# First attention of an eight-layer kernel: engine programs written out, value products issued together, value sums of four heads gathered, residual on GpSimd

## The chip, the cores and the metric

The kernel runs on one core of a Trainium2 chip (trn2). The metric is the device time of one execution in microseconds; three executions of the kernel before were timed and their median counts. Besides, one execution was recorded by the profiler; the durations in this document come from that one.

## The reference, cut to what matters

The program is a chain of four attentions and four feed-forward layers on x, 64 x 64 x 256 in float32, each added to x after a layer norm. Only the first attention is touched by the change:

```python
def _L0_xattn_ref(qkv, y):
    N_HEADS = 16
    bs, width, length = qkv.shape
    ch = width // N_HEADS
    q = qkv.reshape(bs * N_HEADS, ch, length)
    k = v = y.reshape(bs * N_HEADS, ch, -1)
    scale = 1.0 / math.sqrt(math.sqrt(ch))
    weight = jnp.einsum('bct,bcs->bts', q * scale, k * scale)
    weight = jax.nn.softmax(weight.astype(jnp.float32), axis=-1)
    a = jnp.einsum('bts,bcs->bct', weight, v)
    return a.reshape(bs, -1, length)
...
x = x + _L0_xattn_ref(_layernorm(x, axis=-1), ctx_2048)
x = x + _L0_ffn_ref(_layernorm(x, axis=-1), L0_ffn_A, L0_ffn_Bw, L0_ffn_Wg)
```

A head is four channels of 256 positions; there are 1024 heads, and the 256 positions attend to the 256 positions of the context.

## The kernel before, in words

`layer0_attention` works on 32 tiles of 128 rows (32 heads each). A tile is 4 groups (g) of 8 head steps (i); a head step treats four heads, one of each group, side by side in the array. The stage takes the first 960 of the 3698.6 us of the span.

Per head step TensorE issues four energy passes (`pass_e`, L547, two matmuls each, into two PSUM tiles `ps_e` in turn), two passes for the row maxima of the tile two ahead (`pass_a`, L537, into two PSUM tiles `ps_a`), and the value products of the head step before (`values`, L561): for each half c of the context four matmuls with a weight of 5 columns, four channels and a one that gives the denominator. The trace holds two records for each of these float32 matmuls, so 8 records are one half and 16 a whole head step. Energies are the product of bfloat16 parts of k and q (three parts each, made by the `split` functions), and the negated row maximum goes in as two more rows of the weights' depth, so that the exponential needs no further input. Twice in a tile TensorE transposes: `turn_m` (L528, maxima of the next tile) and `turn_v` (L519, values of the next tile).

ScalarE takes the four exponentials of a head step (`exps`, L629, 128 x 512 each) and, four times in a tile, copies two head steps of value sums from PSUM into `raw` (`take_o`, L635), besides two small copies (L619, L623). An energy pass waits until the exponential two passes before it is done; the first exponential of a head step waits for the value products that read the same `pr` tile.

VectorE reduces the maxima (L675, 16 in a tile), splits them into two bfloat16 parts at the end of a tile (L681, L682), and spreads the residual of a tile three back over the last five head steps: a reciprocal (L696), a product (L698), a sum (L691), and the statistics for the next layer norm (L700 to L702). GpSimd splits k and q of later tiles in a loop of six iterations, one for four tiles (L492; L237 to L240, L500, L501). SyncE sends `raw` to DRAM with eight transfers a tile (L438, L439), loads numerators and denominators back in the row layout of x (L442, L443), loads the parts of q and k (L414, L417) and the rows of maxima (L430).

The order of the work is written out by hand: every engine has its own program, and semaphores join them. TensorE and ScalarE run a loop of seven iterations over four tiles (`Fori(0, LOOP)`) and then the last four tiles as straight code; in the loop body most waits go by a register, in the straight code by constants. The loop body ends with the value products of its last head step, so nothing of the pipeline is carried over the loop's edge. In one head step TensorE's order is, with E for an energy pass, A for a maxima pass and V for four value products: E0 A0 E1 V E2 A1 E3 V.

```python
                        for g in range(G):
                            pass_e(t, r, s, i, g)
                            if g % 2 == 0 and ahead:
                                pass_a(t + AHEAD, r2, s2, i, g // 2)
                            if g % 2 == 1 and i:
                                values(t, u, i - 1, g // 2)
```

Of the kernel before, what the change touches and what calls it, by code (L numbers as in the profile page):

```python
# [13 lines left out]
ALU = mybir.AluOpType  # L14
# [3 lines left out]
P = 128  # L18
# [188 lines left out]
def layer0_attention(nc, env, x_in, ctx_in):  # L207
# [8 lines left out]
    W = D  # L216
    HT = P // CH
# [5 lines left out]
    with Stage(env, "l0a") as st:  # L223
# [7 lines left out]
        v5 = [st.sb(f"v5{u}", [P, 2, HT, CH + 1]) for u in range(2)]  # L231
# [23 lines left out]
        with Stage(env, "l0p") as sp_:  # L255
# [12 lines left out]
            with nc.Block() as block:  # L268
# [5 lines left out]
                def _(sp):  # L274
# [16 lines left out]
                    sp.wait_ge(made, 8)  # L291
# [21 lines left out]
                def _(pool):  # L313
# [4 lines left out]
                    for u in range(2):  # L318
                        nc.gpsimd.memset(v5[u][:, :, :, CH:CH + 1], 1.0).then_inc(made, 1)
# [8 lines left out]
                    pool.wait_ge(made, 8)  # L328
# [44 lines left out]
        raw = [st.sb(f"raw{u}", [P, I, W]) for u in range(2)]  # L373
# [5 lines left out]
        o_num = [st.dram(f"o_num{u}", [HT, CH, W]) for u in range(2)]  # L379
        o_den = [st.dram(f"o_den{u}", [HT, 1, W]) for u in range(2)]  # L380
# [19 lines left out]
        v_turned, v_ready, res_done = st.sem("v_turned"), st.sem("v_ready"), st.sem("res_done")  # L400
        steps = st.sem("steps")
        NQK, NM, NO, ND = 16 * 3 * G, 16 * G, 16 * 2 * G, 16 * 2
# [3 lines left out]
        with nc.Block() as block:  # L406
            @block.sync
            def _(sp):
# [23 lines left out]
                def out(t, h, u):  # L432

                    at(sp, o_free, 4 * t + 5)
                    at(sp, nd_loaded[u], ND * h + 1)
                    for g in range(G):
                        heads = slice(I * g, I * g + I)
                        sp.dma_start(o_num[u][heads].rearrange("i c w -> c i w"), raw[u][ROWS * g:ROWS * g + CH]).then_inc(o_stored[u], 16)  # L438
                        sp.dma_start(o_den[u][heads].rearrange("i o w -> o i w"), raw[u][ROWS * g + CH:ROWS * g + CH + 1]).then_inc(o_stored[u], 16)  # L439
                    at(sp, o_stored[u], NO * h + NO + 1, alone=True)  # L440
                    at(sp, res_done, t + 1)
                    sp.dma_start(num[u][:], o_num[u].rearrange("h c w -> (h c) w")).then_inc(nd_loaded[u], 16)  # L442
                    sp.dma_start(den[u][:], o_den[u].to_broadcast([HT, CH, W])).then_inc(nd_loaded[u], 16)  # L443
# [43 lines left out]
            def _(pool):  # L487
                prepare(pool, env)
                pool.sem_inc(k_stored, 1)
                pool.sem_inc(q_stored, 1)  # L490
                c = Chain(pool, p_steps)
                with pool.Fori(0, AFTER) as r:  # L492
# [14 lines left out]
            def _(pe):  # L507
# [43 lines left out]
                def values(t, u, i, c):  # L551
# [4 lines left out]
                    if i % 2 == 0 and c == 0:  # L556
                        at(pe, o_free, 4 * t + i // 2 + 1)
# [2822 lines left out]
```

## Time and profile before

| What | us |
|---|---|
| three timed runs | 3701.2, 3701.35, 3704.7 |
| their median | 3701.35 |
| profiled execution, span | 3698.6 |
| first attention in it, until its last VectorE operation | 958.4 |
| TensorE busy over the whole span | 3026.3 (82%) |
| VectorE busy | 2118.0 (57%) |
| ScalarE busy | 1587.1 (43%) |
| GpSimd busy | 623.8 (17%) |

The profiled execution's own time, as the program is timed, is its span and the some 2.6 us at its two ends that the lowest timed run (3701.2) has over it. The shares are means over eight stages with different limits; the first attention must be read by itself.

### The profile page before, as it was taken

What the parts mean: (1) busy time and instruction counts of PE and PEld (TensorE: products, weight loads), DVE (VectorE), ACT (ScalarE), POOL (GpSimd) and SP (SyncE); (2) the same over time, 40 slices, a digit from 0 to 9 for tenths busy, and PEclk for the clock granted to TensorE, in tenths of its full rate; (3) what the DMA queues carried; (4) which work ended last, traced back from release to release, by engine and by line L of the source; (5) the groups of instructions that cost most, each with busy time, mean ns of one, the idle gap of its engine ahead of it and who ended that gap; (6) DMA issues with size and microseconds to landing.
All of it is one profiled execution on the core that took longest, in us unless ns stands there. A gap on an engine that the chain in (4) does not pass through costs nothing. (4 is left out here: it accounts for less than half of the span.)

```text
span 3698.6 us, 74718 instructions
## 1 busy us (share of the span) xinstructions
PE 3026.3 (82%) x22307; PEld 2223.6 (60%) x22339; DVE 2118.0 (57%) x5013; ACT 1587.1 (43%) x3405; POOL 623.8 (17%) x609
## 2 busy tenths in 40 slices
PE   2999999999688477379986756968639999999999
PEld 0333333433476433156754545857529999999999
DVE  7888888887364378742155450164555555555554
ACT  1787877878422233132323323513333333333332
POOL 4011110100001166521031041075220000000000
PEclk9999999999899799669997577988869999999999
DMA  5123233131501100031113013431130000000000
GB/s 184 34 92 98 90 94 95 55 93 42 171 20 30 32 24 20 4 133 48 57 50 123 0 66 113 140 91 56 46 103 1 6 6 6 0 6 6 6 6 6
DMA packets 219439, 208.09 MB, mean 56 GB/s; under 512 B 43843, under 2 KB 199136, under 8 KB 219126
## 3 DMA queue, kind: packets, MB, share of 16 engines
q1 hardware_dynamic: 210038, 180.62, 15.9%
q0 software_dynamic: 9216, 25.12, 2.0%
q8 instruction: 102, 1.67, 0.2%
q14 instruction: 83, 0.68, 0.1%
HBM read 130.17 MB, written 79.04 MB: 57 GB/s over the span
## 5 line engine op out<-in xcount | busy, mean ns | idle before, releaser
L675 DVE TENSOR_REDUCE l0a_mx<-l0a_ps_a 128x4 f32<-128x1024 f32 x512 | 610.6, 1219 | 137.3 <-PE l0a_ps_a L537 118.5
L629 ACT ACTIVATE l0a_pr<-l0a_ps_e 128x512 f32<-128x512 f32 x1024 | 601.1, 597 | 132.4 <-PE l0a_ps_e L547 110.1
L547 PE MATMUL l0a_ps_e<-l0a_q,l0a_k 128*128 128x256 bf16 x2048 | 401.3, 280 | 33.1 <-issue 22.7
L3328 DVE SCALAR_TENSOR_TENSOR l3f_sg<-l3f_sg,l3f_wt,l3f_ps_u 128x96 f32<-128x96 f32 x1024 | 252.9, 308 | 303.9 <-ACT l3f_sg L920 303.9
L547 PEld LDWEIGHTS l0a_ps_e<-l0a_q,l0a_k 128*128 128x128 bf16 x2048 | 161.6, 99 | 357.6 <-ACT l0a_pr L629 202.7
L920 ACT ACTIVATE l3f_sg<-l3f_ps_g 128x384 f32<-128x384 f32 x256 | 125.9, 492 | 568.5 <-PE l3f_ps_u L833 568.1
L537 PE MATMUL l0a_ps_a<-l0a_k,l0a_q 128*128 128x512 bf16 x1024 | 323.8, 400 | 10.0 <-DVE l0a_mx L675 8.5
L561 PE MATMUL l0a_ps_o<-l0a_pr,l0a_v 128*5 128x256 f32 x4096 | 316.0, 382 | 2.4 <-ACT l0a_raw L635 0.7
L833 PE MATMUL l3f_ps_g<-l3e_gate,l3f_xt 128*128 128x384 f32 x1536 | 315.9, 340 | 0.0
L833 PE MATMUL l3f_ps_u<-l3e_up,l3f_xt 128*128 128x384 f32 x1536 | 309.4, 335 | 0.0
L833 PE MATMUL l3f_ps_y<-l3e_down,l3f_ht 128*128 128x256 f32 x1536 | 306.0, 295 | 1.2 <-DVEq L985 1.2
L833 PEld LDWEIGHTS l3f_ps_u<-l3e_up,l3f_xt 128*128 128x128 f32 x1536 | 271.2, 188 | 0.0
L833 PEld LDWEIGHTS l3f_ps_g<-l3e_gate,l3f_xt 128*128 128x128 f32 x1536 | 258.0, 189 | 0.0
L833 PEld LDWEIGHTS l3f_ps_y<-l3e_down,l3f_ht 128*128 128x128 f32 x1536 | 234.9, 190 | 1.6 <-issue 1.6
L833 PE MATMUL l3f_ps_y<-l3e_down,l3f_hl 128*128 128x256 f32 x768 | 216.4, 282 | 0.0
L984 DVE TENSOR_TENSOR l3f_hl<-l3f_ps_t,l3f_ht 128x384 fp32r<-128x384 f32 x256 | 142.8, 558 | 75.6 <-DVE l3f_sg L3328 65.3
L833 PEld LDWEIGHTS l3f_ps_y<-l3e_down,l3f_hl 128*128 128x128 f32 x768 | 144.4, 188 | 0.0
L537 PEld LDWEIGHTS l0a_ps_a<-l0a_k,l0a_q 128*128 128x128 bf16 x1024 | 99.4, 100 | 50.3 <-DVE l0a_mx L675 35.9
L561 PEld LDWEIGHTS l0a_ps_o<-l0a_pr,l0a_v 128*5 128x5 f32 x4096 | 58.4, 85 | 114.0 <-issue 103.4
L861 PE MATMUL l3f_ps_t<-ident,l3f_sg 128*128 128x128 f32 x768 | 125.5, 272 | 0.3 <-DVEq L973 0.3
L926 ACT ACTIVATE l3f_ht<-l3f_ps_t 128x384 fp32r<-128x384 f32 x256 | 124.3, 486 | 1.3 <-PE l3f_ps_t L861 1.3
L1981 POOL TENSOR_TENSOR l1m_qx<-l1m_xc,l1x_blk 128x1024 f32<-128x1024 f32 x64 | 121.6, 1921 | 2.8 <-ACT l1m_xc L1183 2.8
(535 smaller groups left out, 5279.9 us busy)
## 6 DMA issues: line engine op xcount, KB each, us to landing
l0a_q<-l0a_qs SPq DMA_DIRECT2D x128, 96.0 KB
l0a_k<-l0a_ks SPq DMA_DIRECT2D x128, 96.0 KB
slots_in<-zero SPq DMA_DIRECT2D x1, 10240.0 KB, 33.0
l2e_xi<-slots_in SPq DMA_DIRECT2D x80, 128.0 KB, 2.0
slots_out<-l2e_yo SPq DMA_DIRECT2D x80, 128.0 KB, 1.7
l3w_raw<-l_grouped SPq DMA_DIRECT2D x16, 384.0 KB, 3.8
wbuf<-in_L_ffn_W_dram SPq DMA_DIRECT2D x4, 1408.0 KB, 12.4
l0a_ks<-l0a_kp SPq DMA_DIRECT2D x6, 768.0 KB, 3.3
```

The source lines that it names most:

```text
L537: ins = nc.tensor.matmul(ps_a[gp][:, c], q_sb[s][:, i, c * P:(c + 1) * P], k_sb[s][:, 2 * gp:2 * gp + 2, i, :], start=True, stop=True)
L547: ins = nc.tensor.matmul(ps_e[g % 2][:, c, :], k_sb[s][:, g, i, c * P:(c + 1) * P], q_sb[s][:, i, :], start=True, stop=True)
L561: ins = nc.tensor.matmul(ps_o[ROWS * g:ROWS * g + CH + 1, i % 2, :], v5[u][:, c, I * g + i, :], pr[(i % 2) * G + g][:, c, :], start=(c == ...
L629: nc.scalar.activation(pr[(i % 2) * G + g][:], ps_e[g % 2][:], ACT.Exp).then_inc(e_done, 1)
L675: nc.vector.tensor_reduce(mx[:, :, 2 * gp:2 * gp + 2, i], ps_a[gp][:], AX.X, ALU.max).then_inc(a_free, 1)
L833: ins = nc.tensor.matmul(bank, left, right, start=(first and n == 0), stop=(last and n == len(factors) - 1))
L861: ins = nc.tensor.transpose(ps_t[g % 2][:, j * P:(j + 1) * P], hm[g % 2][:, j * P:(j + 1) * P], env.ident[:])
L920: nc.scalar.activation(sg[g % 2][:], ps_g[g % 2][:, 0:W], ACT.Silu).then_inc(sems.sg_ready, 1)
L926: nc.scalar.activation(ht[g % 2][0][:], ps_t[g % 2][:, 0:W].rearrange("p (c n) -> p c n", c=CH), ACT.Copy).then_inc(sems.ht_ready, 1)
L984: c.link(nc.vector.tensor_tensor(hl[:].rearrange("p c n -> p (c n)"), ps_t[g % 2][:, 0:W], as_f32(ht[g % 2][0]), ALU.subtract))
L1981: nc.gpsimd.tensor_tensor(qx[u][:, c], tl.xc[k % 4][:, c:c + 1, :].to_broadcast([P, HC, P]), blk[:].rearrange("p (h o) -> p h o", o=1).to_ ...
L3328: c.step(nc.vector.scalar_tensor_tensor(h[:, cols], sg[:, cols], w.wt[u][:, k:k + 1], ps[:, cols], ALU.mult, ALU.mult))
```

## The change

Five things change in `layer0_attention`, and nothing outside it.

1. TensorE's and ScalarE's loops are written out over all 32 tiles, with constant waits throughout. VectorE, GpSimd and SyncE keep their loops.
2. All value products of a head step are issued behind the fourth energy pass: E0 A0 E1 E2 A1 E3 V V.
3. Each value weight becomes a slice of 20 columns out of a band of 35 that is zero but for the five columns of before; the slice is shifted by five with each head step, so four head steps add up in one PSUM block of 20 rows. `ps_o` then holds a whole tile; `take_o` runs once a tile, behind the first exponential of head step 1 of the next one, in place of four times, and `out` sends four transfers in place of eight. GpSimd sets the whole band to zero in the prologue and the ones after it.
4. The product and the sum of the residual go to GpSimd, which waits for VectorE's reciprocal of that tile; GpSimd does them between its own pieces of splitting.
5. VectorE takes the maxima of four tiles ahead of its loop (three before); the reciprocal comes at head step 5 (at 3 before), the statistics at 6 and 7, of the tile four back.

```diff
     W = D
+    PACK = 4
+    CELL = CH + 1
+    LEAD = (PACK - 1) * CELL
+    BAND = LEAD + PACK * CELL
...
-        v5 = [st.sb(f"v5{u}", [P, 2, HT, CH + 1]) for u in range(2)]
+        v5 = [st.sb(f"v5{u}", [P, 2, HT, BAND]) for u in range(2)]
...
                     for u in range(2):
-                        nc.gpsimd.memset(v5[u][:, :, :, CH:CH + 1], 1.0).then_inc(made, 1)
+                        nc.gpsimd.memset(v5[u][:], 0.0).then_inc(made, 1)
+                    pool.wait_ge(made, 8)
+                    for u in range(2):
+                        nc.gpsimd.memset(v5[u][:, :, :, LEAD + CH:LEAD + CELL], 1.0).then_inc(made, 1)
...
-                    at(sp, o_free, 4 * t + 5)
+                    at(sp, o_free, t + 2)
                     at(sp, nd_loaded[u], ND * h + 1)
                     for g in range(G):
-                        heads = slice(I * g, I * g + I)
-                        sp.dma_start(o_num[u][heads].rearrange("i c w -> c i w"), raw[u][ROWS * g:ROWS * g + CH]).then_inc(o_stored[u], 16)
-                        sp.dma_start(o_den[u][heads].rearrange("i o w -> o i w"), raw[u][ROWS * g + CH:ROWS * g + CH + 1]).then_inc(o_stored[u], 16)
+                        heads = o_rows[u][I * g:I * g + I]
+                        sp.dma_start(heads.rearrange("(k j) c w -> (j c) k w", k=2), raw[u][ROWS * g:ROWS * g + PACK * CELL]).then_inc(o_stored[u], 16)
...
+                def residual(t, h, u):
+                    at(pool, den_inverted, t + 1)
+                    xt = flat(env.x[:, bass.ds(t, 1), :])
+                    c.link(nc.gpsimd.tensor_tensor(num[u][:], num[u][:], den[u][:], ALU.mult))
+                    c.link(nc.gpsimd.tensor_tensor(xt, xt, num[u][:], ALU.add))
+                    pool.sem_inc(res_done, 1)
+
                 with pool.Fori(0, AFTER) as r:
...
                     split(nc.gpsimd, c, kf, kp)
+                    residual(QUAD * r, 2 * r, 0)
...
                     c.link(nc.gpsimd.tensor_tensor(qf[:], qf[:], nmr, ALU.add))
+                    residual(QUAD * r + 1, 2 * r, 1)
                     split(nc.gpsimd, c, qf, qp)
                     pool.sem_inc(parts_ready, 1)
+                    residual(QUAD * r + 2, 2 * r + 1, 0)
+                    residual(QUAD * r + 3, 2 * r + 1, 1)
                     c.close()
...
+                    j = i % PACK
+                    band = slice(LEAD - CELL * j, LEAD - CELL * j + PACK * CELL)
                     for g in range(G):
-                        ins = nc.tensor.matmul(ps_o[ROWS * g:ROWS * g + CH + 1, i % 2, :], v5[u][:, c, I * g + i, :],
-                                               pr[(i % 2) * G + g][:, c, :], start=(c == 0), stop=(c == 1), skip_group_check=True)
+                        ins = nc.tensor.matmul(ps_o[ROWS * g:ROWS * g + PACK * CELL, i // PACK, :], v5[u][:, c, I * g + i, band],
+                                               pr[(i % 2) * G + g][:, c, :], start=(j == 0 and c == 0), stop=(j == PACK - 1 and c == 1),
+                                               skip_group_check=True)
...
+                for t in range(NT):
+                    r, s, u = t // QUAD, t % QUAD, t % 2
                     for i in range(I):
...
-                            if g % 2 == 1 and i:
-                                values(t, u, i - 1, g // 2)
-                            elif g % 2 == 1 and s:
-                                values(t - 1, 1 - u, I - 1, g // 2)
...
+                            if g == G - 1:
+                                values_of_head_before(t, i)
...
-                with act.Fori(0, LOOP) as r:
-                    for s in range(QUAD):
-                        body(r, s)
...
+                        for g in range(G):
+                            exps(t, i, g)
+                            if t and i == 1 and g == 0:
+                                take_o(t - 1)
...
-                for t in range(AHEAD + 1):
+                for t in range(AHEAD + 2):
                     maxima(t, t % 2)
+                invert(0, 0, 0)
...
-                        maxima(t + AHEAD, (1 + s) % 2, between=residual(t - 1, 2 * r + s // 2, s % 2))
+                        maxima(QUAD * r + s + 2 * AHEAD, s % 2,
+                               between=[lambda: invert(QUAD * r + s + 1, h, (s + 1) % 2)] + stats(QUAD * r + s))
```

Three places show what the diff moves on the engines. The first is TensorE, one head step in the loop (`l0a_ps_e` energies, `l0a_ps_a` maxima, `l0a_ps_o` value sums); before, from the first maxima pass on:

```order
L537 MATMUL l0a_ps_a<-l0a_k,l0a_q 128x512 x2
L31 REGISTER_ALU
L547 MATMUL l0a_ps_e<-l0a_q,l0a_k 128x256 x2
L31 REGISTER_ALU
L561 MATMUL l0a_ps_o<-l0a_pr,l0a_v 5x256 x4
L31 REGISTER_ALU
L547 MATMUL l0a_ps_e<-l0a_q,l0a_k 128x256 x2
L31 REGISTER_ALU
L537 MATMUL l0a_ps_a<-l0a_k,l0a_q 128x512 x2
L31 REGISTER_ALU
L547 MATMUL l0a_ps_e<-l0a_q,l0a_k 128x256 x2
L561 MATMUL l0a_ps_o<-l0a_pr,l0a_v 5x256 x4
```

and in the change, a whole head step:

```order
L569 MATMUL l0a_ps_e<-l0a_q,l0a_k 128x256 x2
L559 MATMUL l0a_ps_a<-l0a_k,l0a_q 128x512 x2
L569 MATMUL l0a_ps_e<-l0a_q,l0a_k 128x256 x4
L559 MATMUL l0a_ps_a<-l0a_k,l0a_q 128x512 x2
L569 MATMUL l0a_ps_e<-l0a_q,l0a_k 128x256 x2
L584 MATMUL l0a_ps_o<-l0a_pr,l0a_v 20x256 x8
```

The four value products that stood between E1 and E2 (5 rows of result, now 20) are now behind E3 with the other four, and the register instructions are gone; E1 and E2 follow each other and show as one row of four.

The second place is ScalarE around a copy of value sums, before:

```order
L635 ACTIVATE l0a_raw<-l0a_ps_o 128x512 [waits l0a_av_done]
L31 ISA [waits l0a_av_done]
L629 ACTIVATE l0a_pr<-l0a_ps_e 128x512 [waits l0a_e_ready]
L31 REGISTER_ALU
L629 ACTIVATE l0a_pr<-l0a_ps_e 128x512 [waits l0a_e_ready]
L31 REGISTER_ALU
L629 ACTIVATE l0a_pr<-l0a_ps_e 128x512 [waits l0a_e_ready]
L31 REGISTER_ALU
L629 ACTIVATE l0a_pr<-l0a_ps_e 128x512 [waits l0a_e_ready]
```

and in the change, from the last exponentials of a tile to the copy that belongs to it and on:

```order
L646 ACTIVATE l0a_pr<-l0a_ps_e 128x512 [waits l0a_e_ready,l0a_av_done]
L646 ACTIVATE l0a_pr<-l0a_ps_e 128x512 [waits l0a_e_ready] x3
L646 ACTIVATE l0a_pr<-l0a_ps_e 128x512 [waits l0a_e_ready,l0a_av_done]
L651 ACTIVATE l0a_raw<-l0a_ps_o 128x512 [waits l0a_av_done,l0a_o_stored1]
L646 ACTIVATE l0a_pr<-l0a_ps_e 128x512 [waits l0a_e_ready] x3
L646 ACTIVATE l0a_pr<-l0a_ps_e 128x512 [waits l0a_e_ready,l0a_av_done]
L646 ACTIVATE l0a_pr<-l0a_ps_e 128x512 [waits l0a_e_ready] x3
```

The wait for the value products (`l0a_av_done`) was an instruction of its own ahead of the first exponential in the loop; now that exponential holds both waits itself. The copy has moved from between two head steps to behind the first exponential of a head step.

The third place is GpSimd's loop, before, the part on q:

```order
L500 TENSOR_TENSOR l0a_qf<-x_res,rstd 128x1024
L501 REGISTER_ALU
L501 TENSOR_TENSOR l0a_qf<-l0a_qf,nmr 128x1024
L237 CAST l0a_qp<-l0a_qf 128x1024
L238 TENSOR_TENSOR l0a_qf<-l0a_qf,l0a_qp 128x1024
L239 CAST l0a_qp<-l0a_qf 128x1024
L240 TENSOR_TENSOR l0a_qp<-l0a_qf,l0a_qp 128x1024
```

and in the change, from the second residual of an iteration on:

```order
L503 TENSOR_TENSOR l0a_num<-l0a_num,l0a_den 128x256
L504 ISA
L504 TENSOR_TENSOR x_res<-x_res,l0a_num 128x256
L241 CAST l0a_qp<-l0a_qf 128x1024
L242 TENSOR_TENSOR l0a_qf<-l0a_qf,l0a_qp 128x1024
L243 CAST l0a_qp<-l0a_qf 128x1024
L244 TENSOR_TENSOR l0a_qp<-l0a_qf,l0a_qp 128x1024
L31 REGISTER_ALU
L503 TENSOR_TENSOR l0a_num<-l0a_num,l0a_den 128x256
L504 ISA
L504 TENSOR_TENSOR x_res<-x_res,l0a_num 128x256
```

Products and sums of the residual (`l0a_num`, `x_res`) now stand ahead of the split of q and behind it, the last of them just ahead of the loop's edge and so of the next iteration's split of k.

## Rows read from the trace of the kernel before

**Rows 1.** Windows: busy us of PE, PEld, DVE, ACT, POOL, then granted clock

```profile
100.00:200.00 100.00, 97.30 (x875) 39.81 (x874) 87.90 (x90) 82.00 (x146) 0.00 (x0) 1.00 0.15 42
```

**Rows 2.** Timeline (start, duration, operation) of TensorE, one head step

```profile
504.46 0.39 PE L547 MATMUL l0a_ps_e<-l0a_q,l0a_k 128*128 128x256 bf16 x2
...
505.12 0.38 PE L547 MATMUL l0a_ps_e<-l0a_q,l0a_k 128*128 128x256 bf16 x2
505.44 0.62 PE L561 MATMUL l0a_ps_o<-l0a_pr,l0a_v 128*5 128x256 f32 x8
505.99 0.39 PE L547 MATMUL l0a_ps_e<-l0a_q,l0a_k 128*128 128x256 bf16 x2
...
507.51 0.39 PE L547 MATMUL l0a_ps_e<-l0a_q,l0a_k 128*128 128x256 bf16 x2
```

**Rows 3.** Timeline of ScalarE, exponentials of the head step from 507.51

```profile
507.94 1.25 ACT L629 ACTIVATE l0a_pr<-l0a_ps_e 128x512 f32<-128x512 f32 x2 [0.28 <-PE l0a_ps_e L547]
```

**Rows 4.** Timeline of TensorE, starts of tiles 0, 29, 30; last head step

```profile
103.41 0.38 PE L547 MATMUL l0a_ps_e<-l0a_q,l0a_k 128*128 128x256 bf16 x2
...
878.19 0.39 PE L547 MATMUL l0a_ps_e<-l0a_q,l0a_k 128*128 128x256 bf16 x2
...
903.01 0.61 PE L547 MATMUL l0a_ps_e<-l0a_q,l0a_k 128*128 128x256 bf16 x4
...
941.74 0.61 PE L547 MATMUL l0a_ps_e<-l0a_q,l0a_k 128*128 128x256 bf16 x4
```

**Rows 5.** Timelines of TensorE, then ScalarE, first loop edge

```profile
208.35 0.39 PE L547 MATMUL l0a_ps_e<-l0a_q,l0a_k 128*128 128x256 bf16 x2 [3.90 <-issue]
...
209.08 1.28 ACT L629 ACT_TABLE_LOAD   x1 [3.97 <-issue]
```

**Rows 6.** Timelines of TensorE, then ScalarE, first head step of tile 28

```profile
855.33 0.39 PE L547 MATMUL l0a_ps_e<-l0a_q,l0a_k 128*128 128x256 bf16 x2 [0.23 <-ACT l0a_pr L629]
...
855.99 0.81 PE L547 MATMUL l0a_ps_e<-l0a_q,l0a_k 128*128 128x256 bf16 x4
...
854.68 3.40 ACT L629 ACTIVATE l0a_pr<-l0a_ps_e 128x512 f32<-128x512 f32 x6
```

**Rows 7.** Timelines of TensorE, then ScalarE, in the straight code

```profile
859.45 0.39 PE L547 MATMUL l0a_ps_e<-l0a_q,l0a_k 128*128 128x256 bf16 x2
...
859.94 1.19 ACT L629 ACTIVATE l0a_pr<-l0a_ps_e 128x512 f32<-128x512 f32 x2 [0.33 <-PE l0a_ps_e L547]
```

**Rows 8.** Timeline of TensorE, the last value products, 16 in one row

```profile
944.64 1.05 PE L561 MATMUL l0a_ps_o<-l0a_pr,l0a_v 128*5 128x256 f32 x16 [0.20 <-ACT l0a_pr L629]
```

**Rows 9.** By line (ns min/median/max): weight loads of 5 and 32 columns

```profile
L561 PEld LDWEIGHTS l0a_ps_o<-l0a_pr,l0a_v x4096: 82/86/90, 107.9 to 945.1; 128*5 128x5 f32 x196
...
L1819 PEld LDWEIGHTS l1g_ps_g<-l1g_xc,l1g_wq x512: 106/110/178, 1167.7 to 1245.6; 128*32 128x32 f32 x171
```

**Rows 10.** By line: a GpSimd product of 128 x 256 elsewhere

```profile
L2846 POOL TENSOR_TENSOR l3x_w_all<-l3x_w_all,l3x_gamma x32: 722/727/735, 2521.1 to 2588.9; 128x256 f32 x28, 128x256 f32<-128x256 f32 x4
```

**Rows 11.** Timelines of VectorE, GpSimd, TensorE where the first two meet

```profile
551.94 1.72 DVE L698 TENSOR_TENSOR l0a_num<-l0a_num,l0a_den 128x256 f32<-128x256 f32 x1
...
551.25 2.13 POOL L240 TENSOR_TENSOR l0a_qp<-l0a_qf,l0a_qp 128x1024 bf16<-128x1024 f32 x1
...
554.85 0.61 PE L537 MATMUL l0a_ps_a<-l0a_k,l0a_q 128*128 128x512 bf16 x2 [0.52 <-DVE l0a_mx L675]
```

**Rows 12.** By line: the product of the residual on VectorE

```profile
L698 DVE TENSOR_TENSOR l0a_num<-l0a_num,l0a_den x32: 412/415/1960, 145.5 to 956.5; 128x256 f32<-128x256 f32 x32
```

**Rows 13.** Timelines of VectorE and GpSimd in the prologue

```profile
13.51 11.08 DVE L183 TENSOR_SCALAR tv<-mv 128x8 f32<-128x8 f32 x1
...
14.15 10.41 POOL L327 MEMSET l0a_k<- 128x4096 uint32 x3
```

**Rows 14.** Timeline of SyncE, first and last transfer of the last tile

```profile
946.38 0.25 SPq L438 DMA_DIRECT2D l0a_o_num<-l0a_raw  x1
...
949.00 0.28 SPq L439 DMA_DIRECT2D l0a_o_den<-l0a_raw  x1
```

More of the change, by code:

```diff
@@ L372, in layer0_attention @@
         pr = [st.sb(f"pr{k}", [P, 2, W]) for k in range(2 * G)]
-        raw = [st.sb(f"raw{u}", [P, I, W]) for u in range(2)]
+        raw = [st.sb(f"raw{u}", [P, 2, W]) for u in range(2)]
         mx = st.sb("mx", [P, 2, G, I])
@@ L378, in layer0_attention @@
         den = [st.sb(f"den{u}", [P, W]) for u in range(2)]
[L379 to L380 removed]
+        o_rows = [st.dram(f"o_rows{u}", [HT, CELL, W]) for u in range(2)]
         ps_a = [st.ps(f"ps_a{k}", [P, 2, 2, W]) for k in range(2)]
@@ L501, in _ @@
                     c.link(nc.gpsimd.tensor_tensor(qf[:], qf[:], nmr, ALU.add))
+                    residual(QUAD * r + 1, 2 * r, 1)
                     split(nc.gpsimd, c, qf, qp)
                     pool.sem_inc(parts_ready, 1)
+                    residual(QUAD * r + 2, 2 * r + 1, 0)
+                    residual(QUAD * r + 3, 2 * r + 1, 1)
                     c.close()
+                for t in range(QUAD * AFTER, NT):
+                    residual(t, t // 2, t % 2)
+                c.close()
             @block.tensor
@@ L572, in _, with values_of_head_before @@
                         turn_m(0, 0, 1)
-                def body(r, s):
-                    t, u = QUAD * r + s, s % 2
-                    s2, r2 = (s + AHEAD) % QUAD, r + (s + AHEAD) // QUAD
-                    last = isinstance(r, int)
-                    ahead = not last or s + AHEAD < QUAD
+                def values_of_head_before(t, i):
+                    n = I * t + i - 1
+                    if n >= 0:
+                        for c in range(2):
+                            values(n // I, n // I % 2, n % I, c)
+                for t in range(NT):
+                    r, s, u = t // QUAD, t % QUAD, t % 2
                     for i in range(I):
@@ L662, in _ @@
+                        if i == 5 and t + 1 < NT:
+                            take_v(t + 1, (t + 1) % 2)
+                take_o(NT - 1)
             @block.vector
@@ L708, in _ @@
                     for s in range(QUAD):
-                        t = QUAD * r + 1 + s
-                        maxima(t + AHEAD, (1 + s) % 2, between=residual(t - 1, 2 * r + s // 2, s % 2))
+                        h = 2 * r + (s + 1) // 2
+                        maxima(QUAD * r + s + 2 * AHEAD, s % 2,
+                               between=[lambda: invert(QUAD * r + s + 1, h, (s + 1) % 2)] + stats(QUAD * r + s))
                         c.close()
-                t = QUAD * LOOP + 1
-                maxima(t + AHEAD, t % 2, between=residual(t - 1, (t - 1) // 2, (t - 1) % 2))
-                for n in range(t, NT):
-                    for step in residual(n, n // 2, n % 2):
+                for n in range(QUAD * LOOP, NT):
+                    if n + 1 < NT:
+                        invert(n + 1, (n + 1) // 2, (n + 1) % 2)
+                    for step in stats(n):
                         c.join()
```

95 lines of the change are left out of this document (35 added, 60 removed).

## Prediction

> **What bounds the kernel now.** I read the windows view first, for the engine that sets the pace; then the timelines of TensorE and ScalarE within one head step, for the wait that ends last there; then the starts of the tiles, for what the loop itself costs; and last the places where VectorE meets GpSimd. In the stretch from 100 to 200 us TensorE is busy 97.30 of 100 us at a granted clock of 1.00, VectorE 87.90 and ScalarE 82.00 [rows 1]. TensorE sets the pace in the steady state, though with little room under the two others. A head step lasts 3.05 us from E0 at 504.46 to E0 at 507.51: E1 follows E0 by 0.66, the value products follow E1 by 0.32, and the next energy pass follows them by 0.55; the second half repeats this [rows 2]. A tile lasts 24.82 us (878.19 to 903.01) [rows 4], which is eight head steps and two turns.
>
> That pace is not kept at the loop's edges. The 29 tiles from 103.41 to 878.19 took 774.78 us [rows 4]; 29 at 24.82 would be 719.8. The missing 55.0 us lie at the six jumps back: at the first, the energy pass at 208.35 comes after 3.90 us of idling that no releaser ends, and ScalarE then loads its function table again for 1.28 us [rows 5]. Nine microseconds for each jump, six jumps.
>
> **The written-out programs: minus 55.0.** TensorE and ScalarE have no jump any more, so this falls away with the table loads. What could replace it is fetching of straight code; tiles 28 to 31 are straight already and tile 29 keeps the 24.82 [rows 4], so I charge nothing. VectorE's and GpSimd's loops keep their jumps, which before fell partly under TensorE's own pauses; they go into the range.
>
> **The order within a head step: plus 12.** With the value products behind E3, E2 comes right behind E1, and E2 needs the first exponential (X0) done, since two PSUM tiles alternate. The trace has one such step: at the start of tile 28, where no value products are due. There X0 starts at 854.68, E2 at 855.33, having waited 0.23 for it, and E3 at 855.99 [rows 6]: 0.65 and 0.66. X0 itself starts 0.43 behind E0 in the loop (507.51 to 507.94) [rows 2, 3], but 0.49 in the straight code (859.45 to 859.94) [rows 7], where it carries both waits itself, as every head step's X0 will. Sixteen records of value products take 1.05 [rows 8], eight 0.62 [rows 2], so the next E0 comes 0.55 + 0.43 = 0.98 behind their start. The new step is 0.49 + 0.65 + 0.66 + 0.32 + 0.98 = 3.10, against 3.05. Over 240 head steps (30 tiles) that is +12. TensorE's own work would be less: with E2 0.22 behind E1 it is 0.88 + 0.66 + 0.32 + 0.98 = 2.84, and 0.26 is now waiting for ScalarE. So the bound moves from TensorE to the round trip energy, exponential, energy; the 0.1 us saved twice a step by fewer changes between wide and narrow products is eaten there.
>
> The Trainium skill (TensorEngine Tiling (Array Packing), section Key Properties) says that a change of tiling mode drains TensorE, so that issuing the value products together should save one drain in and one out in each head step. The trace agrees that a change costs (0.32 from E1 to the narrow products); by the rule alone the head step would be the 2.84, the first rival below.
>
> **Narrow weights of 20 columns: plus 5.** A load of 32 columns takes 110 ns, of 5 columns 86 [rows 9], so one of 20 some 0.013 us more. Most loads lie beside the product before; I take 0.02 for each of 256 head steps. Ends: 0 (all hidden) and 0.05, four groups one after another, +13.
>
> **One copy of value sums in place of four: plus 13.** Three copies a tile go, which cost nothing before because TensorE, not ScalarE, set the pace. The fourth stands between X0 and X1 of head step 1. Exponentials in a row come 0.54 apart ((3.40 − 1.25)/4) [rows 3, 6], and the copy has their shape; X1 goes from 1.03 to 1.57 behind E0, E3 from 1.80 to 2.22: +0.42, 31 times.
>
> **Tiles 30 and 31, without maxima passes: plus 6.** Now 15 head steps take 38.73 us, 2.58 each (903.01 to 941.74) [rows 4]. After: X0 at 0.49, X1 at 1.03, E3 at 1.68, value products at 2.00, next E0 at 2.98. That is +0.40, 16 times.
>
> **The residual on GpSimd: plus 9, ends 0 and 29.** VectorE loses a product and a sum a tile, GpSimd gains two of 0.73 [rows 10]; neither sets the pace by its sum. The place matters. VectorE's product at 551.94 took 1.72, until just behind the end of GpSimd's operation at 551.25 + 2.13 [rows 11]; the same product's median is 0.415 [rows 12]. VectorE is 1.3 late there, and TensorE's maxima pass at 554.85 waits 0.52 for it [rows 11], so 0.6 to 0.8 is hidden. The change starts GpSimd's work from VectorE's reciprocal at head step 5: 1.5 us of residual, then, in three of four tiles, pieces of the split. Two head steps later, with GpSimd in the midst of these, VectorE reaches its statistics' copy and the split of the maxima (a one-input and a two-input operation), which before ran clear of GpSimd. How the three behave there no row shows. Ends: no wait beyond what is hidden (0), or a whole 2.13 less some 0.5, which is 1.6 in each of 18 tiles (3 of 4, six iterations), +29. I take a wait of half an operation's length, 1.1 to 1.2, less 0.65: 0.5 in 18 tiles, nearer the lower end, as the waiting product of rows 11 cost TensorE 0.52.
>
> **Prologue: plus 4; tail: minus 1.** GpSimd's three fills of 4096 took 10.41, 3.47 each [rows 13], so the two bands (2240) cost 1.9 each, and the ones behind them 0.2 more. VectorE's first statistics operation at 13.51 lasts until GpSimd's last fill ends (24.6) [rows 13]; the whole prologue hangs on it, so +4 (lower end 0, if GpSimd has slack there). Tail: eight transfers go out from 946.38 to 949.00, 0.37 apart [rows 14]; four fewer save 1.5, and two GpSimd operations at 0.73 for two at some 0.42 [rows 10, 12] give back 0.6.
>
> **Sum.** −55 + 12 + 5 + 13 + 6 + 9 + 4 − 1 = −7. The profiled execution's span is 3698.6 and would be 3691.6; with some 2.7 us at its ends this stands to the median of 3701.35 as 3694.
>
> **Rivals.** (a) *The joint issue pays.* If exponentials answer sooner than rows 6 and 7 show, the step approaches 2.84: 0.26 less in 240 steps, −62, about 3632. For it: ScalarE is idle for part of each step (82.00 of 100) [rows 1]. Against: the one step in that order waited 0.23 for the exponential [rows 6]. 0.08. A milder form is that step and edges are as summed and the lower ends hold elsewhere (lock, weights and prologue at 0): −25, 3676. 0.16.
> (b) *GpSimd locks VectorE at the tiles' ends*, and the kernel is slower. VectorE's copy, then each half of the split of the maxima, waits for one GpSimd operation after another; the maxima pass of the next tile's second head step waits behind that. At 1.6 in 18 tiles the sum is +13, 3714; with two operations waited out (3.8 net) it is +52, 3753. It decides once a tile loses over 1.3 us net, (9 + 14.4)/18. For it: the one-input operation at 13.51 was held for 11 us by fills [rows 13]. Against: one wait of 1.3 cost 0.52 [rows 11], and the first of these GpSimd operations may be over by then. 0.17.
> The Trainium skill (SBUF — State Buffer, section Who interferes with whom) says that the two engines share one pair of ports under an exclusive lock, held for a whole instruction by whoever issues first, and that a reduction on this chip never takes part. Rows 11 and 13 agree with the lock. By it the operations at the tile's end would each block, the higher figures of this rival.
> (c) *The edges come back.* The straight code has to be brought in as well; if each former jump leaves a third of its 9.2 us behind, 18 us return and the time is 3712; at a tenth it is 3700, no change. For it: VectorE's loop still jumps, and TensorE's pause no longer hides that. Against: tile 29 [rows 4]. 0.09, mostly for no change.
>
> **How the numbers follow.** The forecast, the sum with its terms about as taken, has 0.50. A measurement of this kernel can tell some 0.2% (7.4 us) from no change, and the sum of −7 lies on that line: I give 0.22 of its 0.50 to faster and 0.28 to the same. With (a) that is 0.46 faster; (c) adds 0.08 to the same, 0.36; (b) and the rest of (c) make 0.18 slower. The range goes from 3680, which leaves out the full form of (a) and a little of its milder form, to 3711, which leaves out the upper half of (b).
>
> **What would show it.** In the profile after: no TensorE pause of several us at every fourth tile and no table load in the stage; head steps of 3.10 with E2 waiting some 0.25 for an exponential; +0.4 in head step 1 of each tile; last two tiles' steps near 2.98; VectorE's short operations at tile ends longer than before where they meet GpSimd, and maxima passes that wait for maxima behind them; the prologue's end 4 us later. A head step under 3.0 proves (a); maxima passes waiting over 1.3 us in most tiles prove (b); TensorE pauses without a releaser prove (c).

## The result, and the profile after

The change took 3680.94 us (median of 4 runs, 3680.18 to 3681.71) against 3701.27 (4 runs beside it): 20.3 us less, a ratio of 0.9942 (95% interval 0.9930 to 0.9954). The range, which ends at 3680, held it by a microsecond, and that is luck: the forecast of 7 us less was a third of what came.

The windows view of the change comes first (columns as in [rows 1]), then the timeline of TensorE (a head step, then the starts of tiles 0, 29 and 30 and of the last head step), then that of ScalarE:

```profile
500.00:600.00 100.00, 95.45 (x884) 43.57 (x884) 84.65 (x85) 73.94 (x136) 20.15 (x17) 1.00 0.30 94
```

```profile
517.02 0.39 PE L569 MATMUL l0a_ps_e<-l0a_q,l0a_k 128*128 128x256 bf16 x2
...
517.68 0.87 PE L569 MATMUL l0a_ps_e<-l0a_q,l0a_k 128*128 128x256 bf16 x4
518.39 0.59 PE L559 MATMUL l0a_ps_a<-l0a_k,l0a_q 128*128 128x512 bf16 x2
518.82 0.38 PE L569 MATMUL l0a_ps_e<-l0a_q,l0a_k 128*128 128x256 bf16 x2
519.13 1.06 PE L584 MATMUL l0a_ps_o<-l0a_pr,l0a_v 128*20 128x256 f32 x16
520.13 0.39 PE L569 MATMUL l0a_ps_e<-l0a_q,l0a_k 128*128 128x256 bf16 x2
...
105.67 0.38 PE L569 MATMUL l0a_ps_e<-l0a_q,l0a_k 128*128 128x256 bf16 x2
...
856.10 0.39 PE L569 MATMUL l0a_ps_e<-l0a_q,l0a_k 128*128 128x256 bf16 x2
...
881.78 0.61 PE L569 MATMUL l0a_ps_e<-l0a_q,l0a_k 128*128 128x256 bf16 x4
...
927.43 0.61 PE L569 MATMUL l0a_ps_e<-l0a_q,l0a_k 128*128 128x256 bf16 x4
```

```profile
517.51 2.33 ACT L646 ACTIVATE l0a_pr<-l0a_ps_e 128x512 f32<-128x512 f32 x4 [0.78 <-PE l0a_ps_e L569]
```

A regular head step is 3.11 us (517.02 to 520.13), against 3.05 in [rows 2]: the first exponential X0 starts at 517.51, 0.49 behind E0; the value products come 0.31 behind E3, and the next E0 1.00 behind them. A tile is 25.68 (856.10 to 881.78) against 24.82 in [rows 4], and still 30 tiles, from 105.67 to 881.78, take 776.1 us against 799.6: no tile has a pause without a releaser, and the table load of [rows 5] occurs once behind the first E0.

Two terms bring new waits. The first is the copy of value sums (TensorE, then ScalarE):

```profile
525.36 0.39 PE L569 MATMUL l0a_ps_e<-l0a_q,l0a_k 128*128 128x256 bf16 x2 [0.15 <-ACT l0a_pr L646]
...
523.73 0.60 ACT L646 ACTIVATE l0a_pr<-l0a_ps_e 128x512 f32<-128x512 f32 x1 [0.78 <-PE l0a_ps_e L569]
524.22 0.59 ACT L651 ACTIVATE l0a_raw<-l0a_ps_o 128x512 f32<-128x512 f32 x1
524.70 1.68 ACT L646 ACTIVATE l0a_pr<-l0a_ps_e 128x512 f32<-128x512 f32 x3
```

The second is a tile's end, where VectorE meets GpSimd (VectorE, GpSimd, TensorE, and the copy in ScalarE's timeline):

```profile
546.39 0.97 DVE L701 COPY mv<-st 128x2 f32 x1
547.28 0.18 DVE L685 TENSOR_SCALAR l0a_mhl<-l0a_mx 128x64 bf16<-128x64 f32 x1
547.50 1.02 DVE L686 SCALAR_TENSOR_TENSOR l0a_mhl<-l0a_mx,l0a_mhl 128x64 bf16<-128x64 f32 x1
...
545.21 2.13 POOL L242 TENSOR_TENSOR l0a_kf<-l0a_kf,l0a_kp 128x1024 f32<-128x1024 f32 x1
547.40 1.04 POOL L243 CAST l0a_kp<-l0a_kf 128x1024 bf16<-128x1024 f32 x1
...
550.15 0.60 PE L559 MATMUL l0a_ps_a<-l0a_k,l0a_q 128*128 128x512 bf16 x2 [0.84 <-DVE l0a_mx L679]
...
549.90 0.59 ACT L651 ACTIVATE l0a_raw<-l0a_ps_o 128x512 f32<-128x512 f32 x1
551.01 1.73 ACT L646 ACTIVATE l0a_pr<-l0a_ps_e 128x512 f32<-128x512 f32 x3 [0.52 <-PE l0a_ps_e L569]
```

The copy at 524.22 holds up the next exponential, and E3 waits 0.15 for it (525.36); head step 1 has 3.43 in place of 3.11. VectorE's copy lasts 0.97 in place of 0.17, until GpSimd's operation from 545.21 ends (547.34), and the second half of the split 1.02 in place of 0.23, until the one from 547.40 ends (548.44): together VectorE is 1.6 late, and the maxima pass at 550.15 waits 0.84. The one-input operation at 547.28 met the seam between two of GpSimd's operations (547.34 to 547.40) and took 0.18. In this tile the copy (549.90) costs nothing: it runs while TensorE waits, and the next exponential (551.01) waits for TensorE and not for the copy.

The prologue (VectorE, then GpSimd) and the tail (SyncE, then VectorE) answer to [rows 13] and [rows 14]:

```profile
13.51 0.43 DVE L183 TENSOR_SCALAR tv<-mv 128x8 f32<-128x8 f32 x1
...
16.79 1.30 DVE L188 TENSOR_TENSOR ts<-rstd 128x8 f32<-128x8 f32 x1
18.13 0.17 DVE L189 TENSOR_TENSOR ts<-ts,tv 128x8 f32<-128x8 f32 x1
18.33 10.12 DVE L190 TENSOR_SCALAR ts<-ts 128x8 f32<-128x8 f32 x1
...
18.02 10.40 POOL L334 MEMSET l0a_k<- 128x4096 uint32 x3
...
932.06 1.43 SPq L445 DMA_DIRECT2D l0a_o_rows<-l0a_raw  x4
934.70 0.52 SPq L448 DMA_DIRECT2D l0a_num<-l0a_o_rows  x1
...
941.89 0.17 DVE L701 COPY mv<-st 128x2 f32<-128x2 f32 x1
```

Before, SyncE's load of the last numerators stood here:

```profile
951.81 0.34 SPq L442 DMA_DIRECT2D l0a_num<-l0a_o_num  x1
```

### The profile page after: what moved, and what is told of

Same layout as the page of the kernel before. It is cut to its first block and busy times, and to the rows that moved or that the text cites. A ratio compares the mean times of both kernels' runs of the same rounds, so it can differ in the third digit from the quotient of the medians.

```text
span 3679.7 us, 71850 instructions
## 1 busy us (share of the span) xinstructions
PE 2989.5 (81%) x22307; PEld 2246.5 (61%) x22339; DVE 2097.6 (57%) x4949; ACT 1510.2 (41%) x3303; POOL 674.7 (18%) x675
## 5 line engine op out<-in xcount | busy, mean ns | idle before, releaser
L679 DVE TENSOR_REDUCE l0a_mx<-l0a_ps_a 128x4 f32<-128x1024 f32 x512 | 599.5, 1218 | 130.3 <-PE l0a_ps_a L559 118.7
L646 ACT ACTIVATE l0a_pr<-l0a_ps_e 128x512 f32<-128x512 f32 x1024 | 581.3, 597 | 210.7 <-PE l0a_ps_e L569 198.8
L569 PE MATMUL l0a_ps_e<-l0a_q,l0a_k 128*128 128x256 bf16 x2048 | 390.6, 275 | 35.7 <-ACT l0a_pr L646 12.3
L559 PE MATMUL l0a_ps_a<-l0a_k,l0a_q 128*128 128x512 bf16 x1024 | 309.2, 384 | 22.9 <-DVE l0a_mx L679 21.0
L584 PE MATMUL l0a_ps_o<-l0a_pr,l0a_v 128*20 128x256 f32 x4096 | 271.4, 383 | 0.0
L584 PEld LDWEIGHTS l0a_ps_o<-l0a_pr,l0a_v 128*20 128x20 f32 x4096 | 96.7, 99 | 103.0 <-issue 53.7
L503 POOL TENSOR_TENSOR l0a_num<-l0a_num,l0a_den 128x256 f32<-128x256 f32 x32 | 23.3, 729 | 717.8 <-DVE l0a_den L692 717.8
```

The lines of the kernel that those rows point to most:

```text
L503: c.link(nc.gpsimd.tensor_tensor(num[u][:], num[u][:], den[u][:], ALU.mult))
L559: ins = nc.tensor.matmul(ps_a[gp][:, c], q_sb[s][:, i, c * P:(c + 1) * P], k_sb[s][:, 2 * gp:2 * gp + 2, i, :], start=True, stop=True)
L569: ins = nc.tensor.matmul(ps_e[g % 2][:, c, :], k_sb[s][:, g, i, c * P:(c + 1) * P], q_sb[s][:, i, :], start=True, stop=True)
L584: ins = nc.tensor.matmul(ps_o[ROWS * g:ROWS * g + PACK * CELL, i // PACK, :], v5[u][:, c, I * g + i, band], pr[(i % 2) * G + g][:, c, :], ...
L646: nc.scalar.activation(pr[(i % 2) * G + g][:], ps_e[g % 2][:], ACT.Exp).then_inc(e_done, 1)
L679: nc.vector.tensor_reduce(mx[:, :, 2 * gp:2 * gp + 2, i], ps_a[gp][:], AX.X, ALU.max).then_inc(a_free, 1)
```

## The experiments

All edits are against the change unless said otherwise; times are medians, and "E0 to E0" is from the first head step's start to the last one's, in the profile: 838.3 us before, 821.8 in the change. The kernel before, timed beside each group of experiments, had medians from 3701.27 to 3703.81, so a difference of 2 us between medians of different groups says little; E0 to E0, which came out at 821.8 in both profiles of the change, is the finer measure.

**The loops alone.** The kernel before with TensorE's and ScalarE's loops written out.

```diff
-                with pe.Fori(0, LOOP) as r:
-                    for s in range(QUAD):
-                        body(r, s)
+                for r in range(LOOP + 1):
...
```

> The kernel before with TensorE's and ScalarE's loops written out and nothing else changed. My theory (the loop's edges cost 55 us and the straight code brings nothing in their place): tiles stay at 24.82 us, the first exponential's 0.49 is hidden since E2 comes only after value products; 3648 us, 3645 to 3652 if VectorE's own loop edges now show by 0.3 us each. Rival (straight code has to be fetched): a third of each edge stays, TensorE pauses without releaser, 3665 or more. Rival (VectorE or SyncE used TensorE's pauses to catch up): maxima passes wait for maxima, 3660 or more.

3664.62 us, E0 to E0 803.2: 35 of the 55 us. The loops alone are thus 16 us faster than the whole change. The timelines of TensorE, VectorE and GpSimd in tile 12, and then a row of the windows view, show where most of the rest went:

```profile
426.70 0.61 PE L537 MATMUL l0a_ps_a<-l0a_k,l0a_q 128*128 128x512 bf16 x2 [1.73 <-DVE l0a_mx L671]
...
428.82 1.06 PE L537 MATMUL l0a_ps_a<-l0a_k,l0a_q 128*128 128x512 bf16 x2
...
423.81 1.75 DVE L692 RECIPROCAL l0a_den<-l0a_den 128x256 f32<-128x256 f32 x1 [1.96 <-DMA l0a_den<-l0a_o_den]
...
427.69 1.23 DVE L694 TENSOR_TENSOR l0a_num<-l0a_num,l0a_den 128x256 f32<-128x256 f32 x1
...
426.74 1.89 POOL L501 TENSOR_TENSOR l0a_qf<-l0a_qf,nmr 128x1024 f32<-128x1024 f32 x1 [0.17 <-POOL l0a_qf L500]
```

```profile
428.00:430.00 2.00, 2.00 (x14) 0.74 (x6) 2.00 (x3) 0.76 (x2) 1.86 (x3) 0.50 0.50 150
```

VectorE stands idle 1.96 ahead of the reciprocal, for the denominators: SyncE waits 3.8 until the stores of the value sums have landed, while the transfers of k's and q's parts fill the DMA engines. The product takes 1.23 under GpSimd's 1.89. A maxima pass waits 1.73, and behind that wait two matmuls of the next one take 1.06 in place of 0.59, at a granted clock of 0.50 (1.2 of 2.4 GHz); behind the pause at the first edge of before it was 0.50 too, from 209 to 212. From the first E0 on, 16 maxima passes wait 10.2 us in all here, against 5 with 2.3 us before. The pauses at the edges had hidden this lateness. The second rival holds.

**Loops and residual.** To that, the residual on GpSimd, with the splits made to wait (below) and VectorE's work spread (below); order, weights and copies as before.

> The kernel before with the two loops written out (as in the first experiment) and, added to it, the residual on GpSimd, the splits behind the split of the maxima, and VectorE's work spread; the value products, their weights and the four copies stay as before. Theory (written out alone, the kernel loses some 20 of the 55 us to VectorE's late reciprocal and to residual products that GpSimd holds up): tiles at 24.82 but for 0.5 in each fourth, 15 to 20 less than the first experiment, 3645 to 3650. Rival (the 20 us are a cost of straight code, or of the granted clock): 3660 to 3665.

3650.20 us, E0 to E0 788.3: tiles of 24.82 but for 0.5 in each fourth, whose last value products still stand at the body's end. That is 50 of the 55 us, and the waits of maxima passes are gone but for one of 0.7. VectorE's lateness had thus taken 15 of the 20 us that were missing; which of the three additions gave them back isn't shown, since no run has one of them alone at this pace. The change doesn't depend on the first of them: with the residual back on VectorE (below) it keeps its pace.

**One wait.** The wait for the value products stands on an instruction of its own, ahead of the exponential.

```diff
                         at(act, av_done, I * t + i + 1)
+                        act.sem_inc(act.waited, 1)
                     at(act, e_ready, G * (I * t + i) + g + 1)
```

> The changed kernel with the wait for the value products on an instruction of its own ahead of the first exponential of each head step. Theory (the exponential's round trip sets the step, and two waits on one instruction cost 0.06): first exponential 0.43 behind E0, step 3.05 in place of 3.11, 15 us less, 3666. Rival (the 0.06 has another source): step stays 3.11, 3681. Rival (the round trip doesn't bind): exponential sooner, step the same, 3681.

3670.61: the step is 3.05, X0 0.43 behind E0 (502.84 to 503.27), as the timelines of TensorE and ScalarE show.

```profile
502.84 0.39 PE L569 MATMUL l0a_ps_e<-l0a_q,l0a_k 128*128 128x256 bf16 x2
...
503.50 0.81 PE L569 MATMUL l0a_ps_e<-l0a_q,l0a_k 128*128 128x256 bf16 x4
...
503.27 2.33 ACT L647 ACTIVATE l0a_pr<-l0a_ps_e 128x512 f32<-128x512 f32 x4 [0.46 <-PE l0a_ps_e L569]
```

Of 15 us, 10.3 came: with quicker steps TensorE waits longer for VectorE behind the tiles' ends (head step 1 of tile 21 has 4.33, and 4.11 in the change).

**The copy later, weights wider.** The copy behind the second exponential (`g == 1`); and, another kernel, slices of 32 columns.

> The changed kernel with the copy of value sums behind the second exponential of head step 1 in place of the first. Theory (the copy delays E3 by holding up the second exponential): E3 is free of it, the third exponential has slack, the value products wait 0.1 for the copy; head step 1 near 3.2 in place of 3.43, 6 to 10 us less, 3671 to 3675. Rival (the extra is from VectorE's lateness at the tile's end, not from the copy): head step 1 stays at 3.43, 3681.

> The changed kernel with weight slices of 32 columns in place of 20 (the twelve more are zero). It measures what a column of the narrow weights costs. Theory (loads lie beside products; 0.01 us more a head step came with 15 columns more): again about 0.01 a step, 3 us more, 3681 to 3686. Rival (loads of four column groups come one after another): 0.05 a step and more, 3694.

The later copy: 3681.31, no gain. Tiles in which no maxima pass waits have 3.26 in head step 1, not 3.43, but the others grew by about the same (4.26 for 4.11, 3.68 for 3.52). There the copy had lain under TensorE's wait for VectorE (549.90 above) and cost nothing; behind the second exponential it comes after that wait and costs as much as elsewhere. Columns: 3686.06, step 3.12, 2.4 us from E0 to E0 and 1.1 in the prologue for 12 columns: 0.01 a step, so nearly all of the loads' time is hidden.

**GpSimd kept off VectorE, three ways.** The residual back on VectorE; the splits behind the split of the maxima; VectorE's statistics at head steps 1 and 2 and its reciprocal at 4.

```diff
+                    at(pool, split_ready, QUAD * r + 3, alone=True)
                     split(nc.gpsimd, c, kf, kp)
...
+                    at(pool, split_ready, QUAD * r + 4, alone=True)
                     c.link(nc.gpsimd.tensor_tensor(qf[:], env.x[:, tiles, :], rstd, ALU.mult))
...
                     residual(QUAD * r + 1, 2 * r, 1)
+                    at(pool, split_ready, QUAD * r + 5, alone=True)
```

```diff
-                               between=[lambda: invert(QUAD * r + s + 1, h, (s + 1) % 2)] + stats(QUAD * r + s))
+                               between=stats(QUAD * r + s) + [lambda: None] +
+                               [lambda: invert(QUAD * r + s + 1, h, (s + 1) % 2)] + [lambda: None] * 3)
```

> The changed kernel with the residual back on VectorE, in VectorE's and GpSimd's programs of before. Theory (GpSimd's split holds up VectorE's short operations at the tiles' ends): the tiles of 26.0 and 26.4 us go back to 25.67, 6 us less, tail 0.5 more, 3675. Rival (VectorE's load at these places, not GpSimd, makes it late): waits of maxima passes stay or grow, 3681 to 3690.

> The changed kernel with GpSimd's pieces of splitting made to wait until VectorE has split the maxima of the tile, so that the two don't meet at a tile's end. Theory (GpSimd's work at that place holds up VectorE's short operations): tiles of 26.0 to 26.4 go to 25.67, 6 us less, 3675. Rival (VectorE is late by its own load there): the same tiles as in the change, 3681.

> The changed kernel with VectorE's statistics at head steps 1 and 2 and its reciprocal at 4, in place of 6, 7 and 5. Theory (VectorE's lateness at the tile's end shows only where GpSimd adds to it; elsewhere the copy hides it): tiles at 25.67 stay, the 26.0 and 26.4 fall by what VectorE is earlier; 4 to 6 us less, 3675 to 3677. Rival (the copy alone makes 3.43, GpSimd makes the rest wherever VectorE stands): 3681.

3677.77, 3675.46 and 3676.18; E0 to E0 817.5, 816.1 and 816.3, so 4.2 to 5.7 less than the change. With the residual back on VectorE its product is still held up in some tiles, as in this row of tile 20, but the maxima passes wait only 1.3 us in all, and 30 tiles take 771.9 us against the change's 776.1:

```profile
637.85 1.26 DVE L687 TENSOR_TENSOR l0a_num<-l0a_num,l0a_den 128x256 f32<-128x256 f32 x1
```

With the splits later, tiles have 25.67 from the fourth on, and VectorE's short operations their 0.17 to 0.23:

```profile
542.80 0.17 DVE L704 COPY mv<-st 128x2 f32 x1
543.01 0.20 DVE L688 TENSOR_SCALAR l0a_mhl<-l0a_mx 128x64 bf16<-128x64 f32 x1
543.24 0.23 DVE L689 SCALAR_TENSOR_TENSOR l0a_mhl<-l0a_mx,l0a_mhl 128x64 bf16<-128x64 f32 x1
```

**Value products apart again**, one half behind E1, the other behind E3, with the copy behind head step 0; and **value products ahead of E3**.

```diff
-                            if g == G - 1:
-                                values_of_head_before(t, i)
+                            if g % 2 == 1:
+                                values_of_head_before(t, i, (g // 2,))
```

```diff
-                            if g % 2 == 0 and t + AHEAD < NT:
+                            if g < 2 and t + AHEAD < NT:
...
-                            if g == G - 1:
+                            if g == 2:
```

> The changed kernel with the value products issued in two halves as before (E0 A0 E1 V E2 A1 E3 V) and, as their order needs it, the copy of value sums behind the last exponential of head step 0. Theory (issued together they save 0.2 of changes a step, but the exponential's round trip then binds): step 3.05, no extra in head step 1 but VectorE's lateness, last two tiles 2.58 a step; 15 + 5 to 10 + 6, so 26 to 31 us less than the change, 3650 to 3655. Rival (joint issue is what gives the gain): step 3.2 or more, 3700.

> The changed kernel in the order E0 A0 E1 A1 E2 V V E3: value products still together, but each energy pass that waits for an exponential now has other work ahead of it. Theory (waiting for exponentials binds the step, not TensorE's work): step 2.83 to 2.87 instead of 3.11, 240 times, less what VectorE (22.4 us a tile against some 23.2) then adds; 3615 to 3640. Rival (TensorE's work or the changes between wide and narrow products bind): step stays 3.1, 3681.

Apart: 3671.99, faster than together, but 9 us of gain where 26 to 31 were expected: tiles in which no maxima pass waits have 25.13 (step 3.07), and with no copy to cover it VectorE's lateness costs 0.9 to 1.5 in three of four. Ahead of E3: 3671.30, steps of 3.05 to 3.10, and 2.84 only behind a turn, where 2.83 to 2.87 were expected. The expectation had left out a round trip: E3 and the next E0 are neighbours (the row from 515.40 below), so E1 would come 0.87 behind E3 but waits for E3's exponential and comes 1.08 behind it (516.48).

```profile
515.40 0.61 PE L569 MATMUL l0a_ps_e<-l0a_q,l0a_k 128*128 128x256 bf16 x4
...
516.48 0.39 PE L569 MATMUL l0a_ps_e<-l0a_q,l0a_k 128*128 128x256 bf16 x2
```

**All mends**: one wait, splits later and VectorE's work spread, in two kernels. The first keeps the change's order and has the copy later. The second has the copy where the change has it, and the order E0 A0 A1 E1 E2 V V E3, where 0.86 us or more of other work lies between an energy pass and the pass that needs its exponential.

```diff
                             pass_e(t, r, s, i, g)
-                            if g % 2 == 0 and t + AHEAD < NT:
-                                pass_a(t + AHEAD, (t + AHEAD) // QUAD, (t + AHEAD) % QUAD, i, g // 2)
-                            if g == G - 1:
+                            if g == 0 and t + AHEAD < NT:
+                                for gp in range(2):
+                                    pass_a(t + AHEAD, (t + AHEAD) // QUAD, (t + AHEAD) % QUAD, i, gp)
+                            if g == 2:
```

> The changed kernel with the copy behind the second exponential, the wait on its own instruction, the splits later and VectorE's work spread; the order of the change is kept. Theory (the four costs are separate once VectorE is not late): head step 3.05 and head step 1 at 3.15 to 3.2, tiles near 25.0; 15 + 6 + 7 less, 3652. Rival (VectorE's lateness takes each gain back, as it did when the copy alone was moved): 3665 or more.

> The changed kernel with four mends: the order E0 A0 A1 E1 E2 V V E3 (every energy pass that waits for an exponential has 0.86 us or more of other work ahead of it), the wait for value products on its own instruction, GpSimd's splits behind the split of the maxima, and VectorE's statistics at head steps 1 and 2 and its reciprocal at 4, so that nothing but the maxima is left at a tile's end. Theory (the exponential's round trip and VectorE's lateness bind in the change): steps of 2.85 to 2.95, tiles near 23.9, 3615 to 3635, faster than both kernels. Rival (TensorE needs the 3.05 a step anyhow): 3660 or more. Rival (VectorE, 22.9 us of work a tile, binds): maxima passes wait in most steps, tiles of 24.5 or more, 3640.

The first has 3657.83 and tiles of 25.07: 23.1 us less than the change, where the single mends gave 10.3, 0 and 4.8 to 5.5; the copy's gain shows once VectorE is in time. The second has 3638.31, tiles of 24.28 and a ratio to before of 0.9825 (0.9811 to 0.9838). It is the fastest version, 43 us under the change, though over the 3615 to 3635 that were expected. Its TensorE:

```profile
522.25 0.61 PE L572 MATMUL l0a_ps_e<-l0a_q,l0a_k 128*128 128x256 bf16 x4
522.70 1.03 PE L562 MATMUL l0a_ps_a<-l0a_k,l0a_q 128*128 128x512 bf16 x4
523.56 0.65 PE L572 MATMUL l0a_ps_e<-l0a_q,l0a_k 128*128 128x256 bf16 x4
524.14 1.06 PE L587 MATMUL l0a_ps_o<-l0a_pr,l0a_v 128*20 128x256 f32 x16
525.14 0.61 PE L572 MATMUL l0a_ps_e<-l0a_q,l0a_k 128*128 128x256 bf16 x4
```

A step is 2.89 (E3 and E0 from 522.25, again from 525.14). Head steps 1, 2, 4 and 6 of a tile, which carry the copies and turns, stayed over the expected 2.85 to 2.95 (3.10 to 3.36).

**Repeats.** The kernel before twice more, the change once more.

> The kernel before, unchanged, as a measure of what two profiles of one program differ by. The profile of the change is 16.4 us shorter in the first attention and 2.5 us more in the stages behind it, which the change doesn't touch. Theory (that 2.5 is the difference of two executions): this profile's stages behind the first attention are 2 to 3 us shorter than in the first profile of before, and its ratio to before is 1.000. Rival (the change reaches the later stages): they are as long as in the first profile.

> The kernel before, unchanged, for a third profile, beside the second one of the change on the same chip. By chance: the stages behind the first attention lie 0 to 3 us under the first profile's. By the change: they lie at the first profile's again, within 1 us, as in the second.

> The changed kernel, unchanged, for a second profile. If the stages behind the first attention differ by chance, they lie within 2 us of the first profile's and of the kernel before; if the change itself reaches them, they are again 2 to 3 us under the kernel before.

The ratios of before to itself are 0.9999 and 1.0000; the change again has 3682.05. In the stages behind the first attention, the two profiles of the change lie 2.5 and 2.6 us under the first profile of before, and the two repeats of before 0.6 and 0.2 over it. That looks like the change's own, but the other kernels, whose edits don't touch these stages either, lie anywhere between 3.3 under (splits later) and 0.3 over (loops and residual), and timed executions of one kernel differ by more (3678.16 to 3685.52 for the change). So it stays open whether the 2.5 us belong to the change.

## Why the prediction was off

The bound and the direction were right, and each wait came where it was put. The step that failed is the sum: every cost in it was taken too high, the copy (12.2 for 9.3 us) and GpSimd's lock (9 for 6.0) most, the tail's gain was taken too low, and 2.5 us in the stages behind had no term. Its terms, with what the profiles show:

| Term | forecast | measured |
|---|---|---|
| loop edges, 30 tiles | −55 | −55, nothing in its place |
| order and 20 columns, 30 tiles | +16.7 | +15.9 (25.67 − 0.32 − 24.82, times 30) |
| copy, 29 tiles | +12.2 | +9.3 (0.32 each) |
| GpSimd's lock | +9 | +6.0 (tiles over 25.67) |
| last two tiles, copies and columns with them | +7.1 | +6.9 (45.65 against 38.73) |
| prologue | +4 | +2.3 (E0 of tile 0 at 105.67) |
| tail | −1 | −2.1 |
| stages behind | 0 | −2.5 |
| sum, in the span | −7 | −18.9 |

The first four rows sum to −23.8 where the tiles' starts give −23.5 (tile 0 has no copy). The span fell from 3698.6 to 3679.7; the medians fell 1.4 more. That is the step "with some 2.7 us at its ends": 1.7 lies around a span (3681.43 against 3679.7), so the profile of before was itself some 1 us under its median.

- *Edges.* The full 55 came, but the working had no term for what VectorE catches up with in the pauses: written out alone the loops gave 35. That the change lost nothing here is luck in part. It is not due to the residual on GpSimd, since without that 30 tiles take 771.9 us and not more. What remains is that its tiles are longer than those of the loops alone (25.67 against 24.82), which leaves VectorE more time, and that its value sums take four transfers and not eight; no run separates the two.
- *Order.* 0.49 + 0.65 + 0.66 + 0.31 + 1.00 is the 3.11 that came; one wait gives 3.05 and the last order 2.89, so the round trip binds, as said. Rival (a) failed in the change; in the last version, where no row of a regular step waits for an exponential, the step comes within 0.05 of its 2.84. The rule that a change of tiling mode drains TensorE (the Trainium skill, TensorEngine Tiling (Array Packing), Key Properties) fits that 2.89, though no run changed the number of such changes alone with the waits gone.
- *Copy.* "Exponentials in a row come 0.54 apart" was taken from rows that include a wait; here the copy stands 0.49 behind the exponential and the next one 0.48 behind the copy, so E3 lost 0.32 and not 0.42. In tiles where VectorE is late the copy lies under that wait.
- *Lock.* The forecast was 0.5 in 18 tiles. Measured are 0.68 to 0.73, 0.33 to 0.40 and 0.09 in three tiles of an iteration, and less than 0.1 a tile in the first iteration. The copy of head step 1 covers part of it: these figures are over a tile that pays 0.32 for the copy. The mechanism of rival (b) came, under its price: the splits moved later take it away.
- *Prologue.* GpSimd's fills did end 3.9 us later (28.4 for 24.6), but VectorE's operation at 13.51 took 0.43 this time, and it was a later one, at 18.33, that was held until they ended. Part of the work that stood behind the fills before was done by then, and tile 0 began 2.3 later.
- *Tail.* The four transfers took 1.43 us to issue where eight took 2.9 [rows 14], the 1.5 that was forecast. Another 1.3 came between them and the load that waits for their landing: 2.5 from 949.28 to 951.81 before, 1.2 from 933.49 to 934.70. The residual on GpSimd gave back 0.7, for 0.6 in the forecast.

VectorE and GpSimd met in three ways. In the prologue the two-input product at 18.13 took its 0.17 beside GpSimd's fills, which only write, while the one-input operation at 18.33 was held till they ended. At the tile's end a copy and a two-input operation were held by operations that read. The operation at 547.28, which took 0.18 at a seam, took up to 1.08 in another tile. The trace agrees here with the rule of the lock (the Trainium skill, SBUF — State Buffer, Who interferes with whom): two inputs contend with a GpSimd operation that reads but not with one that only writes, and one-input copies and tensor_scalar operations can contend in the modes that use both ports.

## What to carry to other kernels

A pause on the pacing engine also covers the others' lateness: before an edge is removed, list what the other engines catch up with in it, and expect to lose that part of the gain (here 15 of 55 us) until they are relieved too or the pace leaves them time. Try the parts of a change alone: the loops by themselves beat the whole of it by 16 us. Costs that fall on the same place hide each other, so take them one by one and together; here single mends gave 10, 0 and 5 us and all together 23. And where two PSUM tiles alternate, order the work so that every pass has the other engine's whole round trip of other work before it needs the answer, the pair across the step's border included: that was worth 19.5 us more, with the copy in its first place.

## What the runs showed of the hardware that was not expected

That an exponential with two semaphore waits on itself starts 0.49 behind its energy pass, and one with a single wait 0.43, was known from [rows 3] and [rows 7]; that it is worth 10 us over the stage was not. A wait of 1.73 us on TensorE (426.70) was followed by a granted clock of 0.50 and 1.06 us for work of 0.59. And the stages that no edit touched lay between 3.3 us under and 0.6 over the first profile of before.
